# A two-layer decoder on one core: normalised rows kept whole on the chip, a reordered state space tail, and a last end whose sums, roots and statistics are spread over four engines

### What is the reference?

```python
x = _layernorm(x + _L0_attn_ref(x, ...))      # self attention
x = _layernorm(x + _L0_xattn_ref(x, ctx, ...))
x = _layernorm(x + _L0_ffn_ref(x, ...))       # 8 experts, top 2, F = 1024, own layernorm with gamma and beta
x = _layernorm(x + _L1_attn_ref(x, ...))      # state space scan, 16 states
x = _layernorm(x + _L1_xattn_ref(x, ctx, ...))  # linear attention
x = _layernorm(x + _L1_ffn_ref(x, ...))       # 8 experts, top 2, F = 512, and one shared expert
```

```python
xn = (x - mu) * rsqrt(var + LN_EPS) * gamma + beta
probs = softmax(xn @ Wr + br); scores, idx = top_k(probs, 2)
```

### What does the change do?

1. `m0`: the normalised rows get a tile for all 16 token tiles, at the address that `low_hot` (the digit matrices) takes later. The waits of the ring go; VectorE waits for all four stores and all transposes before the digits.
2. `m0`: TensorE runs products without use (`occupy`) between the router's steps: 4 before the first transposes, 12, 6, 8 and 4 later.
3. State space layer: the skip term (`diag` times `xT`) is added to the sum before the last unit's product and not behind it. G0, G1 and H of chunk 2 go behind the last Z; the fillers are counted anew. H of the earlier chunks moves from position 4 to 7, and two low halves of carried weights from units 54 and 58 to 59 and 61 (four units in all: 53, 55, 59, 61).
4. `m1`, start: GpSimd and TensorE's first row transposes wait for those logits.
5. `m1`, end: in parts 1 to 4 TensorE sums residual and both results of the first two tiles in PSUM, VectorE sums the rest; statistics and normalisation read PSUM for the summed tiles. GpSimd computes the inverse root as a power and the shift. Only the last part keeps ScalarE's root. TensorE runs 42 small fillers ahead of its sums.

```diff
+            with nc.sbuf_tensor(f"{name}_xn", [128, TT, D], fp32) as xn:
+                pass
+            xn_of = lambda t: xn[:, t, :]
...
                     norm_stats(slice(g * GROUP, (g + 1) * GROUP))
-                    if g >= 2:
-                        dve.wait_ge(s_stored[g - 2], 16)
-                        dve.wait_ge(s_tr, (g - 1) * GROUP)
...
                 numbers_by_high_digit()
+                for g in range(GROUPS):
+                    dve.wait_ge(s_stored[g], 16)
+                dve.wait_ge(s_tr, TT)
                 for c in range(4):
                     low_digits(c)
...
+            def occupy(count):
+                for n in range(count):
+                    nc.tensor.matmul(ps[5][:, 0:D], ident[:], bcast[:, 1, :], start=True, stop=True)
+            if not shared:
+                pe.wait_ge(s_rows[1], 16)
+                occupy(4)
...
                 constant(0)
+                occupy(12)
                 count_slots()
-                for e in range(1, 5):
+                for e in range(1, 4):
                     constant(e)
+                occupy(6)
+                constant(4)
+                occupy(8)
                 numbers_of_slots()
                 for e in range(5, E):
                     constant(e)
+                occupy(4)
...
+                if n == N - 1:
+                    for k in range(KD):
+                        nc.tensor.matmul(y_ps[:, k * W:(k + 1) * W], diag[:, k, :], xT[:, k, cols(c)], start=False, stop=False)
                 pe.wait_ge(weighted, u + 1)
                 for k in range(KD):
-                    last = nc.tensor.matmul(..., start=(n == 0), stop=False)
+                    last = nc.tensor.matmul(..., start=(n == 0), stop=(n == N - 1))
                 last.then_inc(pe_summed, 1)
-                if n == N - 1:
-                    for k in range(KD):
-                        last = nc.tensor.matmul(y_ps[:, k * W:(k + 1) * W], diag[:, k, :], xT[:, k, cols(c)], start=False, stop=True)
-                    last.then_inc(y_total, 1)
...
             for job in BEHIND_JOBS.values():
                 behind(CH - 1, job)
                 if job == "Y1":
-                    router("G1", LAST - 1)
-                    router("H", LAST - 1)
-                    occupy(2)
-            occupy(9)
+                    occupy(6)
+            router("G0", LAST - 1)
+            router("G1", LAST - 1)
+            occupy(1)
+            router("H", LAST - 1)
+            occupy(1)
...
             scatter_rows(TILES - 1)
+            if arrivals is None:
+                link(nc.gpsimd.memset(minus_half[:], -0.5))
+                for n, part in enumerate(PARTS[:LAST]):
+                    pool.wait_ge(s_mv, n + 1)
+                    link(nc.gpsimd.tensor_scalar(rstd[:, part], mv[:, part, 1], LN_EPS, None, ALU.add))
+                    link(nc.gpsimd.tensor_tensor(rstd[:, part], rstd[:, part], minus_half[:, 0:part.stop - part.start], ALU.pow))
+                    link(nc.gpsimd.tensor_scalar(shift[:, part], mv[:, part, 0], -1.0, None, ALU.mult))
+                    nc.gpsimd.tensor_tensor(shift[:, part], shift[:, part], rstd[:, part], ALU.mult).then_inc(s_shift, 1)
...
                     dve.wait_ge(s_fin[n], 16)
+                    own = slice(part.start + 2 if part.start in bank_summed else part.start, part.stop)
                     for choice in range(2):
-                        link(nc.vector.tensor_tensor(x[:, part, :], x[:, part, :], fin[:, part, choice, :], ALU.add))
-                    norm_stats(part)
-                    if n >= 1:
-                        final_shift(PARTS[n - 1])
+                        link(nc.vector.tensor_tensor(x[:, own, :], x[:, own, :], fin[:, own, choice, :], ALU.add))
+                    if n == LAST:
+                        norm_stats(part)
+                        break
+                    if part.start in bank_summed:
+                        dve.wait_ge(s_summed, bank_summed[part.start][0] + 1)
+                    for t in range(part.start, part.stop):
+                        last = nc.vector.bn_stats(stats[:, t, :], summed(t))
+                    link(last)
+                    for t in range(part.start, part.stop):
+                        last = nc.vector.bn_aggr(mv[:, t, :], stats[:, t, :])
+                    last.then_inc(s_mv, 1)
...
+            if arrivals is None:
+                for n in range(42):
+                    nc.tensor.matmul(ps[6][:, 0:128], ident[:], ident[:], start=True, stop=True)
+                pe.wait_ge(y_shared, TILES_SHARED)
+                for n, first in SUMMED_ON_PE:
+                    pe.wait_ge(s_fin[n], 16)
+                    for t in (first, first + 1):
+                        addends = (x[:, t, :], fin[:, t, 0, :], fin[:, t, 1, :])
+                        for i, rows_of in enumerate(addends):
+                            last = nc.tensor.matmul(summed(t), ident[:], rows_of, start=(i == 0), stop=(i == len(addends) - 1))
+                    last.then_inc(s_summed, 1)
```

More of the change, by code:

```diff
@@ L756, in moe_layer @@
     LAST = len(PARTS) - 1
+    SUMMED_ON_PE = [(n, PARTS[n].start) for n in range(1, LAST)]
+    bank_summed = {t + i: (k, i) for k, (n, t) in enumerate(SUMMED_ON_PE) for i in range(2)}
     PAIRS = 2 * TT
@@ L803, in moe_layer @@
         if ln_rows is not None:
[L804 to L806 removed]
+            with nc.sbuf_tensor(f"{name}_xn", [128, TT, D], fp32) as xn:
+                pass
+            assert PAIRS * 128 == TT * D
+            xn_of = lambda t: xn[:, t, :]
+            xn_group = lambda g: xn[:, g * GROUP:(g + 1) * GROUP, :]
         low_hot = sb("low_hot", [128, PAIRS, 128], fp32r)
@@ L883, in moe_layer @@
             fin = sb("fin", [128, TT, 2, D])
+            minus_half = sb("minus_half", [128, 4])
         GCONST = 14 + (b_down is not None)
@@ L943, in make_low @@
                chunk(c, (w1s[wb][0], w2s[wb][0])), ALU.subtract).then_inc(done, 1)
-        s_rows = [sem(f"s_rows{n}") for n in range(2)]; s_router = sem("s_router"); s_bias = sem("s_bias"); s_ident = sem("s_ident"); s_gconst = sem("s_gconst"); s_centred = sem("s_centred"); s_scaled = sem("s_scaled"); s_inverse = sem("s_inverse")
+        if not shared:
+            s_rows = [sem(f"s_rows{n}") for n in range(2)]; s_router = sem("s_router"); s_bias = sem("s_bias"); s_ident = sem("s_ident")
+        s_gconst = sem("s_gconst"); s_centred = sem("s_centred"); s_scaled = sem("s_scaled"); s_inverse = sem("s_inverse")
         s_xn = sem("s_xn"); s_tr = sem("s_tr"); s_ev = sem("s_ev"); s_logit = sem("s_logit")
@@ L962, in moe_layer, with summed @@
         if arrivals is None:
-            s_fin = [sem(f"s_fin{n}") for n in range(len(PARTS))]; s_ended = sem("s_ended"); s_shift = sem("s_shift"); s_norm = sem("s_norm")
+            s_fin = [sem(f"s_fin{n}") for n in range(len(PARTS))]; s_ended = sem("s_ended"); s_shift = sem("s_shift"); s_norm = sem("s_norm"); s_mv = sem("s_mv"); s_summed = sem("s_summed")
             s_out = sem("s_out")
+        def summed(t):
+            if t not in bank_summed:
+                return x[:, t, :]
+            bank, half = bank_summed[t]
+            return ps[bank][:, half * D:half * D + D]
         last_landed = [(landed[j % Y_BUFS], transfers(j, Y_BUFS)) for j in range(TILES - Y_BUFS, TILES)]
@@ L1051, in _ @@
             rows_ready(pool)
+            if shared:
+                pool.wait_ge(*carried["logits_in"])
             if not shared:
@@ L1275, in _ @@
                 for n, part in enumerate(PARTS):
[L1276 to L1281, removed]
+                    if n == LAST:
+                        take_root(part, 1)
+                        break
+                    act_e.wait_ge(s_shift, n + 1)
+                    for t in range(part.start, part.stop):
+                        last = nc.scalar.activation(x[:, t, :], summed(t), ACT.Identity, bias=shift[:, t:t + 1], scale=rstd[:, t:t + 1])
+                    last.then_inc(s_norm, 1)
                 act_e.wait_ge(s_norm, LAST)
@@ L1786, in _ @@
                 last_columns(1)
+                pe.wait_ge(*carried["logits_in"])
                 transposes(0)
@@ L1907, in state_space_and_linear_layers @@
         STATS_AT, ROOT_AT, NORM_AT = {"y": 4, "z": 12}, {"y": 4, "z": 12}, {"y": 7, "z": 14}
-        ROUTER_JOBS = {15: ("G0", 1), 0: ("G1", 2), 4: ("H", 2)}
-        LOADS_AT, IDENT_AT, HIGH_AT, LOW_AT = 28, 35, (52, 53, 54, 55), (53, 54, 55, 58)
+        ROUTER_JOBS = {15: ("G0", 1), 0: ("G1", 2), 7: ("H", 2)}
+        LOADS_AT, IDENT_AT, HIGH_AT, LOW_AT = 28, 35, (52, 53, 54, 55), (53, 55, 59, 61)
         E, FT = carried["wr"].shape[2], carried["down"].shape[1]
         def router_jobs_at(u):
-            return [(job, u // N - behind) for job, behind in [ROUTER_JOBS[u % N]] if u // N >= behind] if u % N in ROUTER_JOBS else []
+            return [(job, u // N - behind) for job, behind in [ROUTER_JOBS[u % N]] if 0 <= u // N - behind < LAST - 1] if u % N in ROUTER_JOBS else []
```

(20 more changed lines are left out.)

8 lines of the change are left out of this document (2 added, 6 removed).

### Where does the old version spend its time?

The page is one execution under the profiler, slowest core; times in us unless marked ns, Lnnn a source line. Parts: engine busy times, 40 slices in busy tenths (PEclk is TensorE's granted clock), DMA queues, the critical chain, the costliest instruction groups (busy, mean ns, idle before and its releaser), DMA issues.

```text
span 1543.6 us, 27707 instructions
## 1 busy us (share of the span) xinstructions
PE 1366.4 (89%) x9290; PEld 1103.7 (71%) x9290; DVE 1110.5 (72%) x2430; ACT 929.9 (60%) x2302; POOL 831.1 (54%) x866
## 2 busy tenths in 40 slices
PE   4787999999999999966999999878899998999991
PEld 3566777777777777745899999734556665999891
DVE  4677876766766667646588886389898995867835
ACT  4666565655655556533488884157787873457753
POOL 3655454444444444431588874148796884057740
PEclk9899999999999999975799999988999999999995
DMA  4100000000000000034566657674454331227674
GB/s 150 42 28 7 3 34 1 8 8 1 8 8 2 8 2 1 1 112 171 190 217 229 235 207 235 245 256 134 132 166 130 130 131 55 83 100 242 216 245 173
DMA packets 52942, 167.85 MB, mean 109 GB/s; under 512 B 13178, under 2 KB 22340, under 8 KB 44996
## 3 DMA queue, kind: packets, MB, share of 16 engines
q1 hardware_dynamic: 45316, 145.63, 26.9%
q0 software_dynamic: 7488, 20.46, 4.1%
HBM read 149.28 MB, written 16.78 MB: 108 GB/s over the span
## 4 chain that ended last, share of the span: by engine, by line
PE 32%; DVE 8%; POOL 7%; issue 5%; ACT 3%; DMA 1%; POOLq 0%; DVEq 0%; ACTq 0%; SPq 0%
PE m_ps L1756 9%; PE m_ps L1779 9%; POOL s_hc L2082 4%; PE m_ps L1753 2%; PE m_ps L1774 2%; PE s_yps L2517 2%; DVE s_h L2452 2%; PE m_ps L1736 1%; DVE tokens L1624 1%; DVE m_hs L1552 1%; ACT s_dps L2161 1%; PE m_ps L1704 1%; PE m_ps L1660 1%; DMA table<-m_xn 0%; PE m_ps L1715 0%
## 5 line engine op out<-in xcount | busy, mean ns | idle before, releaser
L306 POOL TENSOR_TENSOR a_pexp<-a_pexp,a_rsum 128x384 f32<-128x384 f32 (+1 forms) x320 | 246.1, 787 | 302.7 <-DVE a_rsum L523 302.7
L396 ACT ACTIVATE a_pexp<-a_ps,a_nmax 128x384 f32<-128x384 f32 (+1 forms) x320 | 180.8, 565 | 171.5 <-DVE a_nmax L519 170.9
L519 DVE TENSOR_REDUCE a_nmax<-a_ps 128x1 f32<-128x384 f32 (+1 forms) x320 | 153.9, 522 | 71.3 <-PE a_ps L620 70.2
L2082 POOL TENSOR_TENSOR s_hc<-s_h,s_bc_rows 128x1024 f32<-128x1024 f32 x64 | 151.0, 2361 | 55.9 <-DVE s_h L2452 55.5
L1756 PE MATMUL m_ps<-m_xT,m_w1s 128*128 128x256 f32 x1032 | 156.9, 290 | 4.4 <-DVE m_xT L1509 4.4
L1779 PE MATMUL m_ps<-m_w2s,m_hs 128*128 128x256 f32 x1032 | 154.1, 286 | 4.5 <-DVE m_hs L1552 3.7
L1103 POOL DMA_INDIRECT m_xrow<-table,m_row_from x78 | 84.4, 1082 | 121.7 <-DVE m_row_from L1451 85.7
L2452 DVE TENSOR_TENSOR_SCAN s_h<-s_dps,s_inp 128x512 f32<-128x512 f32 x128 | 148.8, 1204 | 0.0
L636 PE MATMUL a_ps<-a_ident,a_pexp 128*128 128x128 f32 x896 | 144.3, 274 | 3.4 <-ACT a_pT L255 3.0
L1756 PEld LDWEIGHTS m_ps<-m_xT,m_w1s 128*128 128x128 f32 x1032 | 138.6, 195 | 5.1 <-DVE m_xT L1509 4.8
L1779 PEld LDWEIGHTS m_ps<-m_w2s,m_hs 128*128 128x128 f32 x1032 | 136.6, 192 | 6.4 <-ACT m_yrow L1238 3.4
(11 more groups left out here) (442 smaller groups left out, 3572.9 us busy)
## 6 DMA issues: line engine op xcount, KB each, us to landing
s_bc_rows<-s_bc_table SPq DMA_DIRECT2D x64, 512.0 KB, 3.7
arrived<-in_down SPq DMA_DIRECT2D x29, 1024.0 KB, 6.2
arrived<-in_up SPq DMA_DIRECT2D x23, 1024.0 KB
m_w<-in_up SPq DMA_DIRECT2D x16, 512.0 KB
m_w<-in_down SPq DMA_DIRECT2D x16, 512.0 KB
carried_up<-in_up SPq DMA_DIRECT2D x8, 512.0 KB, 5.8
carried_down<-in_down SPq DMA_DIRECT2D x8, 512.0 KB, 7.8
arrived<-results SPq DMA_DIRECT2D x3, 1024.0 KB, 8.5
```

The lines of the kernel that those rows point to most:

```text
L306: nc.gpsimd.tensor_tensor(pexp[:, r, 0:n], pexp[:, r, 0:n], rsum[:, r:r + 1].to_broadcast([128, n]), ALU.mult).then_inc(normed, 1)
L396: nc.scalar.activation(pexp[:, r, 0:n], ps_s[score_bank(u)][:, 0:n], ACT.Exp, bias=nmax[:, r:r + 1], accum_out=sums[:, r:r + 1]).then_inc( ...
L519: nc.vector.tensor_reduce(nmax[:, u % RING:u % RING + 1], ps_s[score_bank(u)][:, 0:keys_of(u)], AX.X, ALU.max, negate=True).then_inc(maxed, 1)
L2082: nc.gpsimd.tensor_tensor(halves(hc[:, u % HC_RING, :]), halves(h[:, u % H_RING, :]), bc_rows[:, u % BC_RING, 1, :].unsqueeze(1).to_broadc ...
```

### How fast was the old version?

| | |
|---|---|
| time, median of 3 (lowest to highest) | 1532.83 us (1532.12 to 1533.03) |
| profiled execution, its own time | 1545.79 us |
| its span in the trace | 1543.6 us |
| granted TensorE clock, mean of the span | 0.947 |
| TensorE busy (weight loads apart) | 1366.4 us, 89% |
| VectorE busy | 1110.5 us, 72% |
| ScalarE busy | 929.9 us, 60% |
| GpSimd busy | 831.1 us, 54% |

### Did it help?

About level: a run takes 0.49% less time than it did.

| | before | changed |
|---|---|---|
| time, median (lowest to highest), 7 runs each | 1532.12 us (1530.98 to 1533.03) | 1524.9 us (1521.5 to 1528.6) |
| ratio, with its 95% interval | | 0.9951 [0.9937, 0.9964] |
| span of the profiled execution | 1543.6 us | 1523.2 us |
| granted TensorE clock, mean of the span | 0.947 | 0.959 |
| TensorE busy | 1366.4 us, 89% | 1397.0 us, 92% |

The account below looks back on a forecast made before the run. The prediction took three serial stretches, not a single engine, to bound the kernel: first expert layer 5.5 us, state space tail 1.8 and last end 4.4, in total 11.7 us, so 1521 us, range 1515 to 1527.

Parts of the forecast that it names:

- the first expert layer: Start of `m0`: a store wait gone, slot products ending earlier and faster clock, less a DMA deduction; 5.5 us saved.
- the 64 units of the state space layer: State space layer before its tail: the moved weight halves only change place on GpSimd; 0 us.
- the tail behind them: State space tail: skip product leaves the end of the sum, 0.8 us; logits no longer hold up X, 1.0; sum 1.8.
- the last end: End of `m1`: four parts save about 1.4 us each, 5.6 us, and the table load gives back about 1.2; sum 4.4.
- that wait: First expert layer: VectorE idles 3.60 us for a store to the table, of which about 2.4 us is on the path.
- The fillers' part: First expert layer: fillers keep the clock up, so the 32 slot products end about 2.8 us earlier.
- another 1 to 2 us of clock: First expert products after the slot products: a higher clock gains another 1 to 2 us.
- a saturated DMA: First expert layer: DMA is saturated, so gathers that start earlier may land later in relation; 1 us taken off.
- the moved weight halves: State space layer, GpSimd: the weight halves moved to other units only change place; 0 us.
- The danger that the prediction named: Second expert layer's start: small router products let the clock fall to 0.50, about doubling some 12 us of TensorE work.
- The table load behind ScalarE's last normalisation: Last end: the 1.28 us load, formerly out of sight, moves ahead of the last root and gives back about 1.2 us.
- the saving of 5.6 us on VectorE: Last end: two thirds of the additions, the root and shift leave VectorE; four parts save about 1.4 us each.

### Why was the prediction right in its total and wrong in its sizes?

The prediction said 1521.0 us (1515 to 1527), 11.7 us faster; the kernel took 1524.9 us, 7.2 us faster (ratio 0.9951 [0.9937, 0.9964]). It was right that it would be faster, and the time lies in the range. Each of its terms missed in size, by the stages of the two traces: the first expert layer gave 3.4 where 5.5 was forecast, the 64 units of the state space layer 3.6 for 0, the tail behind them 0 for 1.8, the last end 1.9 for 4.4, and the second expert layer's start took back 1.3. That the time still fell into the range is in part luck: by these stages what the prediction had priced, less what the start took back, comes to 4.0 us, which would be 1528.8 us, and the units, which it had at 0, made up the rest.

**The main cause is the wait that the first expert layer lost.** With that layer alone put back the kernel took 1530.56 us, a ratio of 0.9983 [0.9969, 0.9996], so the layer holds 0.32% of the 0.49% gained, 4.9 us by the times (some 2 to 8 with both intervals) and 3.4 us by the stage (320.5 to 317.1 us). It is the only part that the times show by themselves. VectorE no longer stands 3.60 us waiting for a store into the table before it may write the third group of normalised rows, and the stretch to the last product of the logits is 2.8 us shorter (30.3 to 27.5); the prediction gave that wait 2.4.

**The fillers' part came to nothing.** The prediction had them end the slot products 2.8 us earlier and gain another 1 to 2 us of clock in the first expert products, less 1 us for a saturated DMA. Without any filler, but with the wait gone, the kernel took 1526.58 us, ratio 0.9953 [0.9936, 0.997], as good as with them, and its stage was the shortest of all, 315.6 us. The step that failed is that what the slot products gain also reaches the first tile. The slot products took 5.1 us in four traces with fillers and 6.12 in the changed kernel's, where they take 6.99 without, and in those four the first gather by the slot list did come 2.5 us earlier, 55.2 instead of 57.7 us after the layer's start. But in front of the first tile's transposes TensorE's queue still held products that wait for weights from a DMA and then four fillers, 3.00 us, so the transposes start at 62.9 us with fillers and 62.4 without. In the changed kernel's own trace there was a second loss: its twelve fillers, at the lower clock for about half of their 7.55 us, held up the counting products, and VectorE waited 2.67 us for the counts where it had waited 1.31. Its gather started at 57.6 us, no earlier than without fillers. And the clock did not stay up: it was at 0.50 again from 732 to 736 us, in the slot products. The 1 to 2 us of clock in the first expert tile did come, but not from the fillers: from the first tile to the second it takes 10.2 us in all six traces without the ring's waits, one of them without fillers, and 12.4 and 12.3 us in the two with them. In the kernel before the granted clock is 0.50 for 6.8 us of that tile; without the waits, with or without fillers, it is 1.00 over the same stretch. Why the clock stays up there once the waits are gone is not shown; later tiles keep the same pace of about 11.95 us in every trace.

**The units gave 3.6 us where the prediction had 0.** It said that the moved weight halves "only change place", and of the logits of the earlier chunks (H), which moved from position 4 to 7 of a chunk, it said nothing. Of the 3.6 us, 2.7 are steps at units 38, 44, 54 to 55 and 59, in each of five traces with the new places and in none of the three with the old ones. At the old place ScalarE's copy of the router's logits waited 0.84 us for TensorE and took 0.19, in front of the decay factors that VectorE's scan needs, and GpSimd waited 3.37 us for the scan instead of 2.25: 1.12 us for the step at unit 38. The rest, 0.9 us in the changed kernel's trace and 2.8 to 3.2 in three others, goes mostly with the clock: steps of 1.5 to 1.8 us at units 12 to 14 and of 1.7 us at units 33 to 35 appear in just those of the eight traces whose clock did not fall, or fell for less time, a few units ahead (around unit 31: 0.76 or 0.77 over 7 us in the five traces without the step, 1.00 in the three with it). A single comparison of stage lengths would have missed this: with only H and the weight halves back at their old places the units took 255.0 us, as in the changed kernel (254.6), because that execution had both steps of the clock and none of the places'. That the 2.7 us also show in the timed runs is not settled. With only these moves undone the kernel took 1528.91 us, ratio 0.9964 [0.9951, 0.9978], 2.0 us more by the ratios, which overlaps the full change; with the whole state space layer put back it took 1527.27 us, ratio 0.9952 [0.9935, 0.9969], as good as the full change, so this layer as a whole may be worth nothing.

**The tail gave 0 in the changed kernel's trace where 1.8 was forecast.** The order was read rightly: in five of the six traces of kernels with the new order the tail took 20.0 to 20.2 us instead of 21.3 and 21.4. In the changed kernel's own trace the last sums ran at clock 0.50, eight products in 6.77 us, and lost it again.

**The danger that the prediction named came, in small.** It said that the router's small products, now last, would let the clock fall as the second expert layer starts. Windows of its first 3 us, before:

```profile
1305.10:1308.10 3.00, 2.94 (x26) 2.87 (x27) 0.62 (x1) 1.56 (x3) 1.69 (x14) 1.00 0.82 325
```

With the old layer put back:

```profile
1303.50:1306.50 3.00, 3.00 (x27) 2.90 (x27) 0.69 (x1) 1.56 (x3) 1.62 (x13) 1.00 0.84 335
```

With the new layer (last end put back):

```profile
1297.30:1300.30 3.00, 3.00 (x15) 2.80 (x14) 0.00 (x0) 1.24 (x3) 1.87 (x14) 0.50 0.90 352
```

At 0.50 TensorE finishes 15 instructions in the time of 27, busy all the while. From the first transposes of that layer to its slot list it takes 52.6 us with the old layer, and with the new one 53.9 in the changed kernel, where the clock held at first, and 54.3 to 56.9 in the other traces. What the tail gained, 1.3 us, is given back there, one to three times over. The danger was priced at doubling some 12 us of TensorE's work; the start of that layer took 1.3 to 4.3 us more.

**The last end gave 1.9 us instead of 4.4.** The table load behind ScalarE's last normalisation was read rightly: from the last addition to the root's result the stretch grew by 1.1 us, forecast 1.2. This case's trace has 1.28 us for the load. The Trainium skill, page "ScalarE activation tables: per-element evaluation and per-set limits", section "What a function is on this engine", states 1283 ns for a change between functions of different sets; by that, the trace agrees. What failed is the saving of 5.6 us on VectorE, which was worked out as if TensorE's sums were free. VectorE's last addition starts 18.2 us after the load instead of 21.6, 3.4 us earlier, and on the way it waits 3.1 us for TensorE. Six products of 256 columns in full f32 make a part, and they take 2.6 us at clock 1.00, 0.43 us each (from 1506.58 to 1509.16 us); VectorE's own work in a part now takes less. With only two of the three rows summed on TensorE (the third left out) the waits fell to 1.4 us and the end from 28.0 to 26.1 us. Between traces of the new end the load's landing moves this stage too, from 27.7 to 29.0 us. The Trainium skill, page "FP8 and Floating Point Precision", section "TensorE Precision Notes", says that true FP32 goes through the array in four passes; as an estimate from that page's four passes, 4 x 256 columns at 2.4 GHz are 0.43 us, and the trace agrees with its 0.43 us.

### What carries over to other kernels?

Take out the wait first and measure it alone: fillers that raise a clock stand in the same queue as the work that they are to speed up, so count what they hold up (here 3.00 us ahead of the first transposes) against what they gain (2.5 us). When work moves from one engine to another, price it on the engine that gets it and compare the two paces; an offload stops paying where the receiver's pace, here 2.6 us a part, becomes the longer one. A small job that waits for its producer in an in-order queue costs its wait and not its 0.19 us, so where it stands in the cycle is a term of the sum. Before a difference between two traces is given to an edit, compare the granted clock of the same stretch in both: here it made 1.5 to 1.8 and 1.7 us in the units and 2.2 us in the first expert tile.

### What did the runs show of the hardware that was not expected?

- TensorE was busy 4.00 of 4 us from 732 to 736 us and its granted clock was 0.50 there, in the products of 128x40; from 724 to 728, behind the fillers, it had been 1.00. In the kernel without fillers it was 1.00 too, from 722.2 to 725.3 us, and had fallen to 0.50 by 725.4, before its slot products began at 729.4. The fillers moved the fall by some microseconds and did not prevent it.
- A VectorE subtraction of 128x512 took 0.68 us mostly and 1.76 to 2.86 us in 8 or 9 of 73 cases in the second layer's experts, in all eight traces. Each of the slow ones ran beside a tensor operation of GpSimd and ended 0.55 or 0.56 us behind its end (beside one of 1.30 us, from 1415.54 us, the subtraction took from 1414.92 to 1417.40).
- GpSimd's addition of the epsilon and its power take 0.31 and 1.02 us on three numbers a row, and 0.58 and 1.29 us in the last part that it handles, where VectorE's additions of 128x512 run beside them.
